# First x tiles on SyncE's queue, identity products in TensorE's early pauses, and attention's waits five products earlier

**Trace summary.** How to read it: one execution, slowest core, us unless ns; L and a number is a source line. 1 busy time by engine, 2 the same in 40 slices (tenths; PEclk the granted TensorE clock), 3 DMA queues, 4 the chain that set the end, 5 groups by cost and what they waited for, 6 DMA issues and landing times.

```text
span 627.7 us, 11698 instructions; the slowest of 8 cores (625.4 to 627.7 us)
## 1 busy us (share of the span) xinstructions
PE 594.6 (95%) x4064; PEld 312.0 (50%) x4064; DVE 353.6 (56%) x655; ACT 233.2 (37%) x396; POOL 155.0 (25%) x274
## 2 busy tenths in 40 slices
PE   0699999999999999999999999999999999999993
PEld 0454444445555555555555555444444455555552
DVE  4886100200245555555555555345798977888565
ACT  3244110111244444444444444214433334445344
POOL 2300120000333333333333333400334523410000
PEclk9999999999999999999999999999999999999998
DMA  7999849971447677766767763794656798477753
GB/s 220 253 257 224 134 80 159 171 134 26 94 89 157 151 157 167 151 150 154 154 156 151 154 151 104 134 170 165 206 192 190 226 320 258 130 181 244 218 184 136
DMA packets 36940, 105.97 MB, mean 169 GB/s; under 512 B 15106, under 2 KB 15618, under 8 KB 31490
## 3 DMA queue, kind: packets, MB, share of 16 engines
q0 software_dynamic: 15680, 69.21, 47.8%
q1 hardware_dynamic: 21202, 36.00, 21.6%
HBM read 113.57 MB, written 16.78 MB: 208 GB/s over the span
## 4 chain that ended last, share of the span: by engine, by line
PE 91%; DVE 3%; issue 2%; DMA 2%; ACT 1%; DVEq 0%; ACTq 0%; POOLq 0%
PE bank L684 36%; PE bank L748 34%; PE bank L646 16%; PE bank L719 2%; PE bank L702 2%; DVE bnst L1049 2%; DMA xbuf<-x_shard 2%; PE bank L623 1%; PE bank L662 1%; DVE lnbf L1062 0%; ACT fbuf L1005 0%; ACT lnbf L910 0%; DVE fbuf L1185 0%; DVE fbuf L1296 0%; DVEq L405 0%
## 5 line engine op out<-in xcount | busy, mean ns | idle before, releaser
L684 PE MATMUL bank<-lnT,wbf 128*128 128x512 bf16 (+2 forms) x1280 | 226.7, 338 | 0.0
L684 PEld LDWEIGHTS bank<-lnT,wbf 128*128 128x128 bf16 x1280 | 124.0, 98 | 95.6
L646 PE MATMUL bank<-vwbf,lnT 128*128 128x512 bf16 x512 | 113.0, 381 | 0.0
L748 PE MATMUL bank<-Wp,attnT 128*128 128x512 bf16 x512 | 111.2, 379 | 0.0
L748 PE MATMUL bank<-Wf,attnT 128*128 128x512 fp8e4 x496 | 107.2, 379 | 0.0
L748 PEld LDWEIGHTS bank<-Wf,attnT 128*128 128x128 bf16 x496 | 56.2, 113 | 50.9
L748 PEld LDWEIGHTS bank<-Wp,attnT 128*128 128x128 bf16 x512 | 49.8, 98 | 59.7
L646 PEld LDWEIGHTS bank<-vwbf,lnT 128*128 128x128 bf16 x512 | 49.8, 98 | 59.6 <-issue 1.8
L1148 DVE STREAM_TRANSPOSE Dm<-pn 32x256 bf16<-32x256 bf16 x128 | 55.6, 435 | 3.3 <-POOL pn L554 1.5
L1087 DVE TENSOR_TENSOR tstrip<-bank,maskm 128x384 f32<-128x384 f32 x32 | 16.5, 553 | 71.2 <-PE bank L702 71.2
L883 ACT CAST QT<-bank 128x512 bf16<-128x512 f32 x32 | 18.8, 586 | 99.8 <-PE bank L684 99.8
(11 more groups left out here) (108 smaller groups left out, 539.4 us busy)
## 6 DMA issues: line engine op xcount, KB each, us to landing
fwstage<-ffn_wt SPq DMA_DIRECT2D x32, 512.0 KB, 5.7
wbf<-qk_strips POOLq DMA_DIRECT2D x32, 512.0 KB, 10.0
xbuf<-x_shard POOLq DMA_DIRECT2D x8, 1024.0 KB, 18.1
Wp<-proj_wt POOLq DMA_DIRECT2D x4, 2048.0 KB, 31.8
xre<-x_shard POOLq DMA_DIRECT2D x8, 1024.0 KB, 7.2
y_scratch<-abuf POOLq DMA_DIRECT2D x8, 1024.0 KB, 5.2
ybuf<-y_scratch SPq DMA_DIRECT2D x8, 1024.0 KB, 8.0
out<-fbuf POOLq DMA_DIRECT2D x7, 1024.0 KB, 8.6
```

The source lines that it names most:

```text
L646: last = t.matmul(vbanks[n % 4][:], lnT[:, kc * TOK + 128 * vt:kc * TOK + 128 * vt + 128], vwbf[:, (ng % 2) * FULLW + kc * NB:(ng % 2) * F ...
L684: last = t.matmul(qkbanks[gg % 3][:, 0:wd], wslot(2 * ph + is_k)[:, kc * 128:(kc + 1) * 128], lnT[:, kc * TOK + c0:kc * TOK + c0 + wd], st ...
L748: last = t.matmul(bank(i), lhs, rhs, start=(kc == 0), stop=(kc == 15))
```

**Timings so far.**

| what | us |
|---|---|
| median of three runs | 630.22 |
| lowest, highest | 630.1, 631.69 |
| the profiled execution, its own time | 629.29 |
| its span on the slowest core | 627.7 |
| spans of the eight cores | 625.4 to 627.7 |
| TensorE products busy | 594.6 (95%) |
| VectorE busy | 353.6 (56%) |
| ScalarE busy | 233.2 (37%) |
| GpSimd busy | 155.0 (25%) |

**Reference program.**

```python
x = x + _layernorm(attn(_layernorm(x), qkv_w, proj_w, proj_b))
x = x + _layernorm(ffn(_layernorm(x), weight, ...))
# attn: q, k, v = x @ qkv_w.T; scores * mask, softmax over the window of 8; out @ proj_w.T + proj_b
# ffn:  xn @ sign(weight).T * max(abs(weight))
```

**Modification.** SyncE loads tile 1 in two halves of its columns ahead of the halos, and tile 2 behind the identity; GpSimd's queue begins with tile 3. VectorE takes the statistics of tile 1 half by half as it lands, and its order becomes: copy 0, apply 1, statistics 2, copy 1, apply 2 (before: copy 0, statistics 2, apply 1, apply 2, statistics 3, copy 1). TensorE does 44, 30 and 10 products of the identity with itself, 128 columns each, into an unused bank behind the transposes of tiles 0, 1 and 2. In the fourth steps of attention the waits for scores and values stand behind the 10th product of the step, the scores and values still behind the 15th.

```diff
@@ SyncE
+            q.dma_start(out=xs(1)[:, 0:HS], in_=x_hbm[HALO:HALO + 128, 0:HS]).then_inc(x1_half_in, 16)
+            q.dma_start(out=xs(1)[:, HS:D], in_=x_hbm[HALO:HALO + 128, HS:D]).then_inc(x_in[1], 16)
             q.dma_start(out=xhalo[0:8, :], ...).then_inc(x_in[0], 16)
             q.dma_start(out=xhalo[8:16, :], ...).then_inc(x_in[0], 16)
             q.dma_start(out=ident[:], in_=ident_in).then_inc(ident_in_sem, 16)
+            q.dma_start(out=xs(2), in_=x_hbm[HALO + 128:HALO + 256, :]).then_inc(x_in[2], 16)
@@ GpSimd
-            load_x(1)
-            load_x(2)
             load_x(3)
             load_quarter(0)
@@ TensorE
+            def keep_busy(n):
+                for _ in range(n):
+                    t.matmul(banks[7][:, 0:128], ident[:], ident[:], start=True, stop=True)
+
             t.wait_ge(ident_in_sem, 16)
             x_transposes(0)
+            keep_busy(44)
             x_transposes(1)
+            keep_busy(30)
             x_transposes(2)
+            keep_busy(10)
             v_part(0, 0)
...
             for G in range(STEPS):
-                qk(20 * G, 20 * G + 15)
+                qk(20 * G, 20 * G + 10)
+                H = G // 2 - 2
                 if G % 4 == 0 and G >= 4:
-                    scores(G // 2 - 2)
-                    scores(G // 2 - 1)
+                    scores_ready(H)
+                    scores_ready(H + 1)
                     if G >= 8:
-                        values(G // 2 - 4)
-                        values(G // 2 - 3)
+                        values_ready(H - 2)
+                        values_ready(H - 1)
+                qk(20 * G + 10, 20 * G + 15)
+                if G % 4 == 0 and G >= 4:
+                    scores(H)
+                    scores(H + 1)
+                    if G >= 8:
+                        values(H - 2)
+                        values(H - 1)
                 if G == STEPS - 2:
+                    scores_ready(PAIRS - 2)
                     scores(PAIRS - 2)
                 qk(20 * G + 15, 20 * G + 20)
@@ VectorE
-                v.wait_ge(x_in[u], 32 if u == 0 else 16)
+                if u == 1:
+                    v.wait_ge(x1_half_in, 16)
+                else:
+                    v.wait_ge(x_in[u], 32 if u == 0 else 16)
                 for c in range(4):
+                    if u == 1 and c == 2:
+                        v.wait_ge(x_in[1], 16)
...
             x_copy(0)
+            x_apply(1)
             x_stats(2)
-            x_apply(1)
+            x_copy(1)
             x_apply(2)
             x_stats(3)
-            x_copy(1)
             x_apply(3)
```

More of the change, by code:

```diff
@@ L169, in build_program @@
     rstd_ready = sem("x_rstd_ready")
+    x1_half_in = sem("x_tile1_first_half_in")
     applied_v = sem("x_applied_v")
@@ L689, in qk, with scores_ready @@
                         last.then_inc(group_mm, 1)
-            def scores(H):
+            def scores_ready(H):
                 ph, b0 = H // 2, 4 * (H % 2)
@@ L698, in scores @@
                     t.wait_ge(*v_evacuated(31))
+            def scores(H):
+                ph, b0 = H // 2, 4 * (H % 2)
                 for i in range(4):
@@ L704, in scores, with values_ready @@
                 last.then_inc(score_mm, 1)
-            def values(H):
+            def values_ready(H):
                 ph = H // 2
@@ L712, in values @@
                     t.wait_ge(o_ev, H - 1)
+            def values(H):
+                ph = H // 2
                 probs = dm(H).rearrange("p (a u c) -> p a u c", a=4, c=WRAP)
@@ L826, in _ @@
             fill(0, 5)
+            scores_ready(PAIRS - 1)
             scores(PAIRS - 1)
+            values_ready(PAIRS - 4)
+            values_ready(PAIRS - 3)
             values(PAIRS - 4)
@@ L830, in _ @@
             fill(5, 22)
+            values_ready(PAIRS - 2)
             values(PAIRS - 2)
             fill(22, 48)
+            values_ready(PAIRS - 1)
             values(PAIRS - 1)
```

**Forecast.** The prediction took TensorE to bound the kernel, with 91% of the chain its work. From 630.2 us it took 1.0 for the start and 0.4 for attention, giving 628.8 us, range 626.0 to 632.5.

**After the run.** The kernel needs nearly the same time, 0.45% more.

The changed kernel took 633.23 us (median of 5 runs, 632.92 to 633.46) against 630.22 us before (median of 5 runs, 629.6 to 631.69): 1.0045 of the time before, 95% interval 1.0032 to 1.0059. It is 3.0 us slower; forecast was 628.8 us. Two large effects of opposite sign lie under this: the start became 8.1 us longer, and attention 4.2 us shorter. Both are read from the slowest core of one execution; over all eight cores the V products run through 7.6 us later in the mean.

What follows compares the result with a forecast made beforehand.

Steps and rivals of the forecast that it cites:

- The start, forecast 1.0 us shorter: TensorE's work before its dense stretch: 1.0 us gained in all, since later tiles depend on loads that fill the DMA engines.
- no clear lead: Tile 1's load on SyncE's queue: it was there at 11.31 us before, and half a queue's share would not clearly better that.
- 2.5 us from the earlier apply of tile 1: VectorE at the start: applying tile 1 ahead of tile 2's statistics takes 2.5 us off tile 1's path.
- 1.8 us from a faster TensorE: After TensorE's start pauses, identity products remove the slow pace: tile 2's transposes save 0.8 us, four V products about 1.0.
- the 44 would outlast the pause: TensorE before tile 1's transposes, a 6.25 us pause: 44 identity products at 0.12 us take 5.2 us and can outlast it.
- Attention, forecast 0.4 us shorter: Attention's moved waits on TensorE: 0.03 us gained in each of 15 steps, counted as 0.4 us.
- between the 80 products and the scores there is no visible gap: Attention on TensorE: the 80 products ahead of the scores take 14.09 us, their columns need 13.8, and waits are long met.
- a ceiling of 0.3 us in each of 15 steps: Attention's moved waits: at most 0.3 us gained in each of 15 steps, if all of that were theirs.
- The strongest way to the other side: At the start, halos and tile 2 land 5 us later, the 44 products run late, V products begin 3 later: 633 us.

**Why the prediction was wrong.**

**The main cause.** Loading tiles 1 and 2 from SyncE's queue instead of the head of GpSimd's makes the kernel slower. Done alone to the kernel before it cost 8.7 us (637.68 against 628.98 us), and taken out of the changed kernel it left 625.85 us, faster than before. The moved waits of attention gave back 4.6 us (624.71 against 629.3 us when done alone). 8.7 - 4.6 = 4.1 us, of which the change measured 3.0. The kernel before itself came out at 628.98, 629.3 and 630.22 us in the three sets of runs, so the rest of about 1 us is not resolved.

**The start, forecast 1.0 us shorter, came out 8.1 us longer.** The forecast saw that the halos would land behind 1 MB of tile 1 and that tile 1 would get "no clear lead", and still booked only the gains: 2.5 us from the earlier apply of tile 1 and 1.8 us from a faster TensorE, cut to 1.0. The step that failed is that one: it set a known cost against the gains and gave it no price. The row that had the price was in view. VectorE takes the halos first, 2.5 us, and everything behind in its order waits. Tile 1, at the head of SyncE's queue, was complete at about 11.0 us, as early as before; but the statistics of the halos behind it went from 4.83 to 13.49 us, so tile 1's went from 11.31 to 16.51 and its transposes from 18.49 to 24.70. With the halos and the identity put ahead of tile 1 on that queue, the halos' statistics were back at 4.82 us, but tile 1 was complete only at 19.32 us, tile 2's statistics began at 25.93, and the time was 637.18 us. So on SyncE's queue either the halos or tile 1 come late.

The packets of the two queues in the changed kernel's trace show how. From 3 to 7 us SyncE's queue had the DMA engines almost alone: 200 to 255 packets on each core, against 0 to 29 of GpSimd's, whose transfers had been issued from 1.60 us on. That fits tile 1 not being late; the traces do not show what held GpSimd's queue back. From then on the halos, the identity and tile 2 shared: from 9 to 13 us the slowest core took 142 packets from SyncE's queue and 141 from GpSimd's, whose large transfers of x and of V weights nobody needed before the first tiles. In bytes the shares were unequal, 0.17 MB against 0.88 MB, since the packets of the halos and the identity are small. With the halos first it was tile 1 that shared: from 9 to 15 us each queue gave 122 packets, SyncE's 0.44 MB, while in the kernel before GpSimd's queue alone moved 1.77 MB in that stretch. The Trainium skill says that each DMA engine goes round between the queues that have work, a packet at a time ("DMA: Bandwidth & Descriptors", section "Queues, rings and completion order"). The equal counts agree with it, though the profile's packets need not be the page's unit. Two things were not tried: statistics of tile 1 ahead of those of the halos on VectorE, and tile 1 in one transfer on SyncE's queue, which would have packets of 8 KB and not of 4.

**The gains that were booked did not reach the V products.** This is a second step that failed, though a smaller one. With the loads of tiles 1 and 2 put back and the rest of the change kept, tile 1's transposes began at 15.89 us instead of 18.49, the 2.5 us counted for its path, and the first four V products at 22.23 instead of 24.58. But TensorE then stood 2.90 us for VectorE's copy of tile 2, which in the new order stands behind the statistics and the apply of tile 3, and the next 20 V products began at 27.82 us against 27.81 before. The V products ran through from 62.95 us, against 62.17 before.

**The identity products.** The forecast feared that the 44 would outlast the pause. They did: tile 1 was normalised at 22.86 us and its transposes began at 24.70. But without any of them the kernel took 633.2 us, so they were not the loss. The forecast's gain, a faster pace right after the pauses, was real too (1.06 us for 16 transposes instead of 1.87, 1.03 for four V products instead of 1.91) and was worth nothing, because TensorE then stood 2.90 us for VectorE's copy ahead of tile 3 and its granted clock fell to 0.55 in the stretch from 34.2 to 38 us, so that the next 20 V products took 6.17 us instead of 4.48. Before the fall it had been busy in 1.49 of the 4 us from 29 to 33. Doing a stage faster just ahead of a wait only lengthens the wait.

**Attention, forecast 0.4 us shorter, came out 4.2 us shorter.** The failed step is "between the 80 products and the scores there is no visible gap", from which each move of the waits was priced at 0.03 us. There is indeed none that the waits cause there: the 0.42 us without a weight load ahead of the scores are the same before and after. The forecast looked only in front of the group. The time lay inside it, between products whose weight loads follow each other every 12 to 17 ns: waits long met stood between the two sets of scores, ahead of the values and between the two sets of values, and cost 0.32 us in each of the periods. The forecast had named a ceiling of 0.3 us in each of 15 steps, and that is close to the answer, but by coincidence: its 0.3 was what the 80 products take (14.09 us) above their columns (13.8), and they still take 14.09 us. With the waits in one place directly ahead of the scores, behind a product of 0.21 us, the time was the same (624.86 us) as with them five products earlier (624.71 us), so what matters is that none stands between short products. The Trainium skill gives TensorE a queue of 64 instructions and says that it pulls weight loads ahead of running products ("TensorE: Matmul & The Clock Gate", section "Architectural detail: the array is 16× 32×32, not 1× 128×128"). An explanation that fits, and that was argued and not shown, is a sequencer that gets through met waits while long products run and not while short ones do; no run here shows the depth.

**The strongest way to the other side** was given as 633 us, by halos and tile 2 landing 5 us late. The time hit it, 633.23, but by luck, since the sum was another: the halos 8.7 us late, not 5, the V products 8.1 us late, not 3, and 4.2 us back in attention.

**What to carry to other kernels.**

A second queue gives its first transfer a lead at best. When the first queue holds large transfers that are not needed yet, what stands further back on the second must share with them; here keeping everything needed first at the head of the queue that carries the rest, and only small transfers on the other, was 8.7 us faster. If a small transfer gates the first link of the chain, price what is put in front of it before counting any gain behind it. Then follow a gain to the next wait: 2.4 us won ahead of one were gone behind it. Waits that were long met cost nothing measurable behind a product of 0.21 us, and about 0.1 us (an estimate: 0.32 us over three places) at each place between products of 15 to 30 ns, so gather them ahead of the first short product.

**What the runs showed of the hardware.**

- Met waits on TensorE between short products cost in total 0.32 us a period, although the list of waits named almost none of it: the gaps stood as "issue" of 0.16 us, or vanished in a group's duration (0.55 against 0.38 us for 32 weight loads).
- While both queues have work, the DMA engines take about as many packets from one as from the other, whatever their size: 142 and 141 from 9 to 13 us in the changed kernel, for 0.17 and 0.88 MB; 122 and 122 from 9 to 15 us with the halos put first, for 0.44 and 0.50 MB.
- The second half of tile 1 took 9.5 us from issue to landing when only the first half stood ahead of it on SyncE's queue, and 16.5 us with the halos and the identity, 160 KB, ahead of both. In the second case GpSimd's packets shared the engines with it, and both queues together moved 156 GB/s from 9 to 15 us, against 295 GB/s in the kernel before.
- The record of the granted clock can be at 1.00 where the products run at half pace: in the kernel without identity products the stretch from 22 to 29 us shows 1.00, and 16 transposes in it take 1.87 us, which later take 1.05 or 1.06. There the pace of equal products is the better witness of the two levels, 1.2 and 2.4 GHz.
